# Two pairs of half tiles for VectorE in place of three, in every third block of layer 1's attention

**Trace summary.** One profiled execution on the slowest core, in us unless ns is written; L12 is line 12 of the kernel. 1 busy time (PEld: TensorE's weight loads), 2 busy tenths in 40 slices (PEclk: granted clock), 3 DMA queues, 4 the chain that ended last, 5 costly groups with the idle time before them and its releaser, 6 DMA issues.

```text
span 4822.3 us, 89699 instructions; the slowest of 8 cores (4791.4 to 4822.3 us)
## 1 busy us (share of the span) xinstructions
PE 4086.2 (85%) x30560; PEld 1362.9 (28%) x30560; DVE 2887.0 (60%) x3812; ACT 3739.6 (78%) x3419; POOL 412.0 (9%) x433
## 2 busy tenths in 40 slices
PE   6859979999998999987998978777878787777768
PEld 3422212222222333343444422222222222222224
DVE  6742221222322333377764778888888888888873
ACT  5738978998898999852222489999999999999970
POOL 2210110000000000021002310000000000000001
PEclk9958988999999999998999999999999999999999
DMA  4150341120103000173333100000000000000008
GB/s 106 58 122 22 76 71 28 33 68 25 33 26 91 17 17 26 36 235 136 105 105 120 49 29 15 15 17 15 15 15 15 16 15 15 15 15 17 15 24 268
DMA packets 207656, 258.10 MB, mean 54 GB/s; under 512 B 103412, under 2 KB 146421, under 8 KB 205556
## 3 DMA queue, kind: packets, MB, share of 16 engines
q1 hardware_dynamic: 184724, 183.67, 13.3%
q0 software_dynamic: 22496, 68.70, 5.5%
HBM read 195.16 MB, written 92.26 MB: 60 GB/s over the span
## 4 chain that ended last, share of the span: by engine, by line
PE 52%; ACT 25%; issue 10%; DVE 7%; DMA 6%; ACTq 0%; POOL 0%; DVEq 0%; SPq 0%; POOLq 0%
ACT l_PT L1799 17%; ACT l0a_PT L783 7%; PE l_PS L1735 7%; PE l_PAV L1757 5%; PE l0f_PS L1096 5%; PE l0f_PAV L1110 4%; PE l0a_PS L653 4%; PE l_PLH L1431 3%; PE f_PP L715 3%; PE l0a_PS L661 2%; PE l0a_PAV L680 2%; PE g_PK L1975 2%; PE g_PV L2002 2%; PE g_PR L1988 2%; PE l0a_PSM L688 2%
## 5 line engine op out<-in xcount | busy, mean ns | idle before, releaser
L1799 ACT ACTIVATE l_PT<-l_PS,bound 128x1536 bf16<-128x1536 f32 (+1 forms) x1365 | 1799.9, 1455 | 84.5 <-PE l_PS L1735 83.1
L783 ACT ACTIVATE l0a_PT<-l0a_PS 128x1536 bf16<-128x1536 f32 (+6 forms) x922 | 1031.2, 1164 | 139.4 <-PE l0a_PS L661 127.5
L1735 PE MATMUL l_PS<-l_qw,l_kT 64*128 64x512 bf16 x4096 | 696.2, 388 | 388.7 <-ACT l_PT L1799 310.6
L1757 PE MATMUL l_PAV<-l_PT,l_V 128*64 128x512 bf16 x3712 | 543.1, 396 | 0.0
L1158 ACT ACTIVATE l0f_PT<-l0f_PS,bound 128x1536 bf16<-128x1536 f32 (+1 forms) x330 | 475.8, 1500 | 57.6 <-PE l0f_PS L1096 55.5
L1735 PEld LDWEIGHTS l_PS<-l_qw,l_kT 64*128 64x128 bf16 x4096 | 163.3, 93 | 934.6 <-issue 934.6
L653 PE MATMUL l0a_PS<-l0a_shift,l0a_ones 32*128 32x512 bf16 (+3 forms) x2304 | 362.1, 385 | 75.1 <-ACT l0a_PT L783 68.9
L661 PE MATMUL l0a_PS<-l0a_qT,l0a_kT 32*128 32x512 bf16 (+3 forms) x2304 | 360.5, 380 | 0.0
L1820 DVE TENSOR_SCALAR l_u<-l_PS,l_top 128x512 uint32<-128x512 f32 x384 | 287.9, 750 | 116.8 <-PE l_PS L1735 114.0
L1768 PE MATMUL l_PSM<-l_PT,l_ones 128*32 128x512 bf16 x3712 | 352.1, 392 | 0.0
L1835 DVE SCALAR_TENSOR_TENSOR l_wb<-l_wa,l_mt 128x1024 f32<-128x1024 f32 x192 | 278.5, 1450 | 20.4 <-DVE l_wa L1832 0.5
(11 more groups left out here) (247 smaller groups left out, 5236.4 us busy)
## 6 DMA issues: line engine op xcount, KB each, us to landing
l_x<-x SPq DMA_DIRECT2D x32, 512.0 KB, 3.5
tail_x<-x SPq DMA_DIRECT2D x32, 512.0 KB, 5.1
x<-tail_x SPq DMA_DIRECT2D x32, 512.0 KB, 3.8
g_x<-x SPq DMA_DIRECT2D x32, 512.0 KB, 4.5
a<-g_x POOLq DMA_DIRECT2D x32, 512.0 KB, 4.1
l_bc<-recs SPq DMA_DIRECT2D x128, 128.0 KB, 3.0
fin_x<-a SPq DMA_DIRECT2D x32, 512.0 KB, 6.2
out<-fin_x POOLq DMA_DIRECT2D x32, 512.0 KB, 6.3
```

The costliest lines, as they stand in the source:

```text
L783: a.activation(cols(B.PT[k % A_NPT], cnt, lead), cols(B.PS[k % 2], cnt, lead), AF.Exp, bias=0.0, scale=1.0).then_inc(B.s_exp, 1)
L1735: ins = pe.matmul(B.PS[k % 2][:, o:o + 512], A.kT[v][64 * ii:64 * ii + 64, 128 * kt:128 * kt + 128], B.qw[n % 2][64 * ii:64 * ii + 64, :], ...
L1757: ins = pe.matmul(B.PAV[64 * ii:64 * ii + 64, :], A.V[:, 256 * kt + 64 * gr:256 * kt + 64 * gr + 64], probs(pair[ii]), start=(j == 0), sto ...
L1799: a.activation(B.PT[k % R_NPT][:, lo:hi], B.PS[k % 2][:, lo:hi], AF.Exp, bias=K.a1.cb[:], scale=0.125).then_inc(B.s_exp, 1)
```

**Old kernel.**

| | us |
|---|---|
| time, median of 3 runs | 4835.66 (4829.16 to 4884.43) |
| the profiled execution's own time | 4823.9 |
| its span, slowest core (cores: 4791.4 to 4822.3) | 4822.3 |
| ScalarE busy, whole span | 3739.6 (78%) |
| TensorE busy, whole span | 4086.2 (85%) |
| VectorE busy, whole span | 2887.0 (60%) |
| stretch 2840 to 4670 (layer 1's attention): ScalarE / VectorE / TensorE busy | 1752.30 / 1574.54 / 1453.48 of 1830.00 |

**Task.**

```python
q = (x @ w_q).reshape(B, S, 16, 64).transpose(0, 2, 1, 3)
k = (x @ w_k).reshape(B, S, 4, 64).transpose(0, 2, 1, 3)
v = (x @ w_v).reshape(B, S, 4, 64).transpose(0, 2, 1, 3)
q = _apply_rope(q)
k = _apply_rope(k)
k = jnp.repeat(k, 4, axis=1)
v = jnp.repeat(v, 4, axis=1)
scores = jnp.einsum('bhqd,bhkd->bhqk', q, k) / 8
attn = jax.nn.softmax(scores, axis=-1)
out = jnp.einsum('bhqk,bhkd->bhqd', attn, v)
```

**Modification.** In the blocks whose end falls on the end of a period of three key tiles (every third block: number 2, 5, ..., 62, 21 of 64) VectorE gets two pairs, large groups (0, 1) and (4, 5) of the block, in place of three, (0, 1), (3, 4) and (7, 8). ScalarE takes what is left. The pairs are numbered on through the blocks, and VectorE's program for these blocks is written out in another order.

```diff
 R_DVE = ((0, 1), (3, 4), (7, 8))
+R_DVE_SHORT = ((0, 1), (4, 5))
 R_LAG = (4, 4, 4)
...
+def r_dve(n):
+
+    return R_DVE_SHORT if NT * (n + 1) % 3 == 0 else R_DVE
+
+
+R_FIRST = [sum(len(r_dve(x)) for x in range(n)) for n in range(len(R_WINS) + 1)]
+
+
 def r_split():
...
-        for j, (x, y) in enumerate(R_DVE):
-            out[full[x]] = (len(R_DVE) * n + j, 1)
-            out[full[y]] = (len(R_DVE) * n + j, 0)
+        for j, (x, y) in enumerate(r_dve(n)):
+            out[full[x]] = (R_FIRST[n] + j, 1)
+            out[full[y]] = (R_FIRST[n] + j, 0)
     return out
...
+R_BLOCK = [n for n in range(len(R_WINS)) for _ in r_dve(n)]
...
-            add(p // len(R_DVE), *late.pop(p)[1])
+            add(R_BLOCK[p], *late.pop(p)[1])
...
-                    late[p] = (min(m + R_LAG[p % len(R_DVE)], NT * (n + 1) // 3),
+                    late[p] = (min(m + R_LAG[p - R_FIRST[n]], NT * (n + 1) // 3),
                                ((-1 - p, 0, kt), d1))
...
     for n in range(len(R_WINS)):
-        p = nj * n
+        p = R_FIRST[n]
         first(2 * p)
         if n:
             evac(n - 1)
         first(2 * p + 1)
         bits(p)
+        if len(r_dve(n)) == 2:
+            recips(n - 1)
+            third(p)
+            product(p)
+            first(2 * p + 2)
+            first(2 * p + 3)
+            bits(p + 1)
+            third(p + 1)
+            product(p + 1)
+            continue
         first(2 * p + 2)
```

More of the change, by code:

```diff
@@ L1806, in dve_ra @@
     split = sorted(R_SPLIT)
-    nj = len(R_DVE)
     v.tensor_scalar(B.top[:], K.a1.cb[:], R_LOG2E * 2.0 ** 23, R_TOP * 2.0 ** 23, OP.mult,
```

**Forecast.** The prediction took ScalarE's exponentials as the bound where the change acts. Its terms, +18 us of added exponentials, -30 us for the first stall and -26 us for the second, made -38 us: 4798 us, range 4778 to 4820 us.

**After the run.** New time over old: 0.9908, so faster.

With the change the kernel took 4807.3 us in the median of 20 runs (4778.75 to 5076.49), against 4845.11 us of the kernel before (20 runs, 4821.63 to 5130.34). The ratio is 0.9908, interval 0.9885 to 0.9931: about 44 us less (33 to 56). In some executions of either kernel the cores of one die run at a lower clock and the time is up to 300 us longer; the ratio leaves those out.

What follows compares the result with a forecast made beforehand.

Steps and rivals of the forecast that it cites:

- The bound: Between 2840 and 4670 us ScalarE's exponentials limit the kernel, standing idle only 76 to 83 us, all waiting for scores.
- the price: In 21 of 64 blocks ScalarE gets two more half tiles of 429 ns each: +18 us, all on the path.
- The main cause: At every third block boundary the third pair delays VectorE's first read; ScalarE's 1.43 us stall should vanish, -30 us.
- The step on the second stall: At those boundaries the stall before the second read shrinks as the eviction comes 1.5 us earlier: 20 to 30 us.
- The sum: For the whole kernel: +18 us of exponentials, -30 us first stall, -26 us second stall, together -38 us.
- The strongest way to the other side: Both boundary stalls come from eviction and second read, and stay; ScalarE still gets 18 us: 4854 us, no separate chance given.

**Why the prediction was right, and where one step of it missed.**

**The bound and the price were right.** The forecast took ScalarE's exponentials as the limit and charged the change 21 x 2 half tiles at 429 ns, 18 us. With two pairs in those blocks but the second one at the block's end, so that no stall changed, the stage grew by 17.7 us. The Trainium skill, "ScalarE: Activation LUTs", section "What ACT_TABLE_LOAD costs", has 0.833 ns for each element of a row, an estimate of 427 ns for 512 columns; the trace, 2005 against 1576 ns, agrees.

**The main cause was right.** The forecast said that the block's third pair keeps VectorE busy up to the boundary in every third block, so the next block's first read comes late, TensorE cannot write the next scores, and ScalarE stands 1.43 us. That is what the change removes: the first of TensorE's two waits for VectorE's reads (42 waits, 74.7 us in all) is gone at each of the 21 boundaries, and the stall of 1.43 us with it. The second wait stays (1.72 us at one boundary), booked to ScalarE by the profile. Two runs show the cause from both sides. With two pairs but the second one late, the waits and the stalls stayed (42 waits, 74.1 us; ScalarE idle 83.4 us). With three pairs but the third one's arithmetic cut short, the first wait and stall went, and the stage became 55.2 us shorter with ScalarE's work unchanged. The first stall's sum over the 21 boundaries before is 30.7 us (19 of about 1.43, two of 1.78), against 30 in the forecast.

**The step on the second stall missed in its reason, and in size.** The forecast had the block boundary's second stall, in front of the second read, shrink by 20 to 30 us of 45, 26 in the sum, "as the eviction comes 1.5 us earlier". But the chain that makes it, from the second group's scores over the last values, the eviction's two copies and the second read, is nearly as long as before: 2.54 us from those scores to the read before (3063.93 to 3066.47), 2.46 us after (3116.19 to 3118.65). At boundaries with the clock at 2.4 GHz the stall went only from 1.00 us to about 0.9 us, some 2 us in all. The rest came with TensorE's clock: before, TensorE waited 1.77 us for the first read, and at 16 of 21 boundaries (14 on core 4) the second stall then ran at 1.2 GHz, the chain took 3.38 us in place of 2.54 at one of them, and the stall grew to 1.47 to 2.23 us, with small stalls behind it; after, the clock was low at 6 of 21. On core 4 ScalarE's idle time at the boundaries fell from 75.3 to 23.8 us, by 51.5; less 30.8 for the first stall there, the second and the small ones gave 20.7 us: inside the 20 to 30, but not 26. That the clock is what stretched it is read from boundaries with either clock, not from a run that fixes the clock. Nor is the first wait alone the reason for the low clock: with three pairs kept and only the eviction moved behind the second read, that wait stayed and the clock fell at 6 of 21.

**The sum came out closer than its terms, which is luck.** The stage gained 37.6 us by the median of the cores, against 38 forecast: 55.2 us of stalls less 17.7 us of exponentials. But those 55.2 us are some 51 us of idle time and some 4 us that the forecast had no term for, and these stand in for the 5 us by which the second stall fell short. Two exponentials without a stall between them overlap: of 1536 and 1024 columns they take 1.54 and 1.11 us alone and 2.54 us together. Each stall breaks one such overlap of 0.11 us. With three pairs and the third one cut short, ScalarE's busy time for the same instructions fell from 1800.6 to 1795.7 us on core 4. The interval of the whole kernel's gain (33 to 56 us around 44) holds the forecast's 38.

**The strongest way to the other side** was that both stalls come from last values, eviction and second read alone, and stay: 4854 us. Half of it is true. With three pairs kept and only the eviction moved behind the second read, the second stall went and the stage was 46.9 us shorter; but the first stayed at 1.42 us, so that one is the third pair's.

**What to carry to other kernels.**

When a helper engine must read a shared buffer before it can be written again, place its long jobs so that it is idle when the next read comes up; the work itself may cost nothing and its end position everything. Before taking work off the helper, look at the order of its own queue: here a copy that could wait stood ahead of a read on which the limiting engine hung, and moving it took out more of the stage (46.9 us) than the lighter load did (37.6 us), though in the whole time the two cannot be told apart (ratios 0.9891 and 0.9908). A stall in front of TensorE can cost twice, once as itself and once in the clock behind it, so removing the first of two stalls may shrink the second: here the boundaries with a low clock fell from 16 to 6 of 21.

**What the runs showed of the hardware.**

In the kernel before, TensorE's clock fell to half at 16 of 21 boundaries on core 1, each time behind the first of its two waits of about 1.7 us and before the second began; at 5 the same pattern left it at 1.00. With only the second wait left, as in the changed kernel, it fell at 6 of 21, and with only the first left, the eviction being moved behind the second read, at 6 of 21 too. So one such wait can be enough. What decides is not settled here.

In the profiled execution after, TensorE's clock on cores 0 and 1 was low, at 0.81, for some 340 us (about 3930 to 4270), and not on cores 2 and 3 of the same die. Windows of core 0, then of core 2 (the last three columns are clock, DMA share, GB/s):

```profile
4050.00:4250.00 200.00, 179.24 (x1294) 45.13 (x1294) 146.20 (x164) 195.80 (x145) 10.17 (x7) 0.81 0.07 16
```

```profile
4050.00:4250.00 200.00, 160.16 (x1340) 45.34 (x1338) 158.01 (x177) 197.30 (x150) 9.89 (x7) 0.99 0.07 16
```

It cost the two cores 10 to 12 us of the stage (1848.6 and 1850.9 against 1838.4). The Trainium skill, "TensorE: Matmul & The Clock Gate", section "Seeing it yourself", tells of a current limit that takes "the whole die" to 13/16 of the clock, 0.81; the size agrees with the 0.81 here, but in this trace two of the die's four cores kept 0.99, and the measurement decides.
